# A vision tower kernel on one core: the units of the prologue put in another order on four engines, and two more weight rows centred on ScalarE

## The diff under test

No operation is added or taken away but two: the centring of weight rows 4 and 5, which GpSimd did, is done by ScalarE (`CENTRE_LAST` is 6). `parameters`, which makes the factors q of the heads, and all other units keep their code. What is new is their order on PE, ScalarE, GpSimd and VectorE up to the loop. `first_attention` no longer takes halves of `w_base` between its chunks; they stand in the list by themselves. A GpSimd wait on `tab_phase` before `table_b(2)` is gone, and the copy of the router's columns gets a function of its own.

```diff
         BY_POOL = (1, 3, 5)
-        CENTRE_LAST = 4
+        CENTRE_LAST = 6
...
@@ -527,63 +527,90 @@
             dt_transposes()
             block_sums(0)
             block_sums(1)
+            block_sums(2)
             wa_transposes(0)
             x_transposes(0)
-            block_sums(2)
+            block_sums(3)
+            pe.wait_ge(rt_in, 16)
+            pe.transpose(small[:, HALF - rt_rows:HALF], rt_stage, ident[0:rt_rows, 0:rt_rows]).then_inc(rt_t, 1)
             wa_transposes(1)
-            block_sums(3)
+            block_sums(4)
+            block_sums(5)
             wa_transposes(2)
-            block_sums(4)
             k_transposed(0)
             wa_transposes(3)
-            block_sums(5)
             block_sums(6)
             block_sums(7)
+            pe.wait_ge(kt_lo, 1)
+            wa_rows_ready(NWT // 2)
+            first_attention(0, [0])
             wa_transposes(4)
+            first_attention(0, [1])
+            first_attention(0, [2])
+            first_attention(0, [3])
             x_transposes(1)
             wa_transposes(5)
-            pe.wait_ge(kt_lo, 1)
-            wa_rows_ready(NWT // 2)
-            first_attention(0, range(0, 2))
             wa_transposes(6)
-            first_attention(0, range(2, 4))
             wa_transposes(7)
-            first_attention(0, range(4, 6))
-            pe.wait_ge(rt_in, 16)
-            pe.transpose(small[:, HALF - rt_rows:HALF], rt_stage, ident[0:rt_rows, 0:rt_rows]).then_inc(rt_t, 1)
-            x_transposes(2)
+            first_attention(0, [4])
+            first_attention(0, [5])
+            first_attention(0, [6])
             wb_half(0)
             wb_half(1)
-            first_attention(0, range(6, KC))
+            first_attention(0, [7])
+            wa_rows_ready(NWT)
+            first_attention(1, [0])
+            first_attention(1, [1])
+            first_attention(1, [2])
+            first_attention(1, [3])
+            first_attention(1, [4])
+            wb_half(2)
+            wb_half(3)
             k_transposed(1)
-            wa_rows_ready(NWT)
-            first_attention(1, range(KC), {0: 2, 2: 3, 3: 4, 4: 5, 6: 6, 7: 7})
+            x_transposes(2)
+            first_attention(1, [5])
+            wb_half(4)
+            wb_half(5)
+            first_attention(1, [6])
+            wb_half(6)
+            wb_half(7)
+            first_attention(1, [7])
             wb_half(8)
-
+            wb_half(9)
             pe.wait_ge(h2_ready, 1)
             pe.wait_ge(kt_lo, 2)
-            half = {1: 9, 2: 10, 3: 11, 4: 12, 5: 13, 6: 14}
-            for k in range(KC):
-                attention(1, k)
-                if k == KC // 2 - 1:
-                    pe.wait_ge(kt_turned, 2)
-                    h2_transposes(0, 0)
-                if k in half:
-                    wb_half(half[k])
-            wb_half(15)
+            attention(1, 0)
+            attention(1, 1)
+            pe.wait_ge(kt_turned, 2)
+            h2_transposes(0, 0)
+            wb_half(10)
+            wb_half(11)
+            attention(1, 2)
+            attention(1, 3)
             pe.wait_ge(h2t_lo, 1)
             pe.wait_ge(cat_lo, 1)
             lora_router(0)
+            wb_half(12)
+            attention(1, 4)
+            wb_half(13)
+            wb_half(14)
+            attention(1, 5)
+            attention(1, 6)
+            attention(1, 7)
+            x_transposes(3)
+            wb_half(15)
+            k_transposed(2)
             pe.wait_ge(wb_high, 2 * NWT)
             pe.wait_ge(wb_low, 2 * NWT)
-            for k in range(KC):
-                if k == KC // 2:
-                    k_transposed(2)
-                if k == KC - 3:
-                    x_transposes(3)
-                if k == KC - 2:
-                    gated_transpose(0)
-                base(0, k)
+            base(0, 0)
+            base(0, 1)
+            base(0, 2)
+            base(0, 3)
+            base(0, 4)
+            base(0, 5)
+            gated_transpose(0)
+            base(0, 6)
+            base(0, 7)
             pe.wait_ge(lorb_lo, 1)
             pe.wait_ge(hwt_lo, 1)
             experts()
...
+            q_tanh(0)
+            q_sines(0)
+            sines(0)
+            wa_centre(0)
+            exponentials(0)
+            wa_centre(1)
+            wa_centre(2)
+            wa_copies(0)
+            x_rows_twice(0)
+            wa_centre(3)
+            x_rows_twice(1)
             act.wait_ge(ldt_in, 16)
             act.activation(junk[:, 0:1], ldt[:, 0:1], ACT.Exp)
             act.wait_ge(consts_in, 16)
-            wa_centre(0)
-            x_rows_twice(0)
-            q_tanh(0)
-            exponentials(0)
-            q_sines(0)
-            sines(0)
-            wa_copies(0)
-            sines(1)
-            q_sines(1)
-            wa_centre(1)
             wa_copies(1)
-            wa_centre(2)
+            wa_centre(4)
             wa_copies(2)
-            wa_centre(3)
-            x_rows_twice(1)
-            q_tanh(1)
-            exponentials(1)
             k_high(0)
             wa_copies(3)
+            sines(1)
+            exponentials(1)
             wa_copies(4)
+            wa_centre(5)
             wa_copies(5)
+            x_rows_twice(2)
+            q_tanh(1)
             wa_copies(6)
-            x_rows_twice(2)
             wa_copies(7)
+            q_sines(1)
             wb_highs(0)
             wb_highs(1)
-            k_high(1)
-            for i in range(2, 6):
-                wb_highs(i)
             k_sum(0)
             k_deviation(0)
-            wb_highs(6)
-            wb_highs(7)
+            wb_highs(2)
+            wb_highs(3)
             act.wait_ge(lora_in, 16 * KC)
             act.wait_ge(rt_copied, 1)
             act.activation(wr[:, :, 0, :], cat_raw, ACT.Copy).then_inc(cat_hi, 1)
+            k_high(1)
+            wb_highs(4)
+            wb_highs(5)
+            exponentials(2)
+            wb_highs(6)
+            wb_highs(7)
             wb_highs(8)
-            exponentials(2)
+            wb_highs(9)
             h2_centre(0, 0)
-            wb_highs(9)
+            h2_deviation(0, 0)
+            h2_high(0)
+            sines(2)
             wb_highs(10)
-            sines(2)
+            x_rows_twice(3)
             wb_highs(11)
             wb_highs(12)
-            h2_high(0)
-            for i in range(13, 2 * NWT):
-                wb_highs(i)
             k_sum(1)
             k_deviation(1)
-            h2_deviation(0, 0)
+            wb_highs(13)
+            wb_highs(14)
+            wb_highs(15)
+            exponentials(3)
+            h2_centre(1, 1)
             act.wait_ge(lorb_in, 16)
             act.activation(lb_hi[:, :], lb_raw[:, :], ACT.Copy).then_inc(lorb_hi, 1)
-            x_rows_twice(3)
-            exp_and_sin(3)
             k_high(2)
             gated_high(0)
-            h2_centre(1, 1)
+            sines(3)
             h2_deviation(1, 1)
...
             parameters(0)
             table_b(0)
             wa_lows(1)
-            wa_centre(4)
-            wa_centre(5)
             wa_lows(3)
             wa_centre(6)
             wa_centre(7)
+            wa_lows(5)
             table_b(1)
-            wa_lows(5)
-            parameters(1)
-
             pool.wait_ge(cat_hi, 1)
             pool.tensor_tensor(wr[:, :, 1, :], cat_raw, wr[:, :, 0, :].bitcast(F), ALU.subtract).then_inc(cat_lo, 1)
-            pool.wait_ge(tab_phase, 4)
+            parameters(1)
             table_b(2)
...
+            def router_columns():
+                dve.wait_ge(rt_t, 1)
+                dve.tensor_copy(cat_raw[:, :, E * R:CAT],
+                                small[:, HALF - rt_rows:HALF].rearrange("p (e k) -> p k e", e=E)).then_inc(rt_copied, 1)
...
             dt_exponential()
+            signs()
             mask_sums(0)
-            signs()
             dec_and_turn()
+            phases(0)
+            q_arguments(0)
             wa_mask(0)
+            reciprocal_of_tanh(0)
             mask_sums(1)
-            q_arguments(0)
-            phases(0)
-            reciprocal_of_tanh(0)
-            q_arguments(1)
-            phases(1)
+            mask_sums(2)
             wa_mask(1)
-            mask_sums(2)
+            wa_mask(2)
             mask_sums(3)
+            mask_sums(4)
+            decay_b(0)
             wa_lows(0)
-            wa_mask(2)
             reciprocal_of_norm(0)
-            decay_b(0)
-            mask_sums(4)
+            mask_sums(5)
             v_factors(0)
             wa_mask(3)
+            wa_mask(4)
             table_v(0)
+            mask_sums(6)
+            mask_sums(7)
             wa_lows(2)
-            mask_sums(5)
-            wa_mask(4)
-            mask_sums(6)
+            phases(1)
             wa_mask(5)
-            mask_sums(7)
+            k_low(0)
             wa_mask(6)
-            k_low(0)
-            k_turn(0)
-            wa_mask(7)
+            q_arguments(1)
```

(47 more changed lines are left out.)

## What the kernel has to compute

```python
# x (16, 128, 64, 2); L = 1024; H = 128 heads
def _L0_tok_ref(log_dt, Lambda, W, L):            # W is x
    ...
    Wc = Wc * num * _reciprocal(den * Lam, EPS)
    P = dt_Lambda[..., None] * pos - P_max[..., None]
    K = jnp.einsum('chn,hnl->chl', Wc, jnp.exp(P))
    return K.real.astype(jnp.float32)              # (16, 128, 1024)

def _L0_attn_ref(data, weight, mask):              # 1024 x 1024, 32 x 32 blocks
    block_mask = mask.reshape(nb, BLOCK_H, kb, BLOCK_W).astype(jnp.float32).sum(axis=(1, 3)) > 0
    ...
    w_masked = weight * elem_mask.astype(weight.dtype)
    return jnp.einsum('bsk,nk->bsn', data, w_masked)

def _L0_ffn_ref(x, W_base, b_base, W_router, b_router, lora_A, lora_B):
    base_out = jnp.einsum('bsd,od->bso', x, W_base) + b_base
    weights = sparsemax(jnp.einsum('bsd,ed->bse', x, W_router) + b_router)
    h = jnp.einsum('bsd,edr->bser', x, lora_A)
    return base_out + jnp.einsum('bser,bse,ero->bso', h, weights, lora_B)

h = _L0_tok_ref(L0_tok_log_dt, L0_tok_Lambda, x, 1024)
h = h + _L0_attn_ref(_layernorm(h), L0_attn_weight, L0_attn_mask)
h = h + _L0_ffn_ref(_layernorm(h), ...)
```

## The kernel as it stood

| | before |
|---|---|
| median of 3 runs | 529.93 us (529.54 to 531.51) |
| span of the profiled execution | 527.4 us |
| PE / PEld busy | 482.6 us (91%) / 408.0 us (77%) |
| DVE busy | 410.9 us (78%) |
| ACT / POOL busy | 256.1 us (49%) / 125.7 us (24%) |
| mean granted TensorE clock | 0.982 |
| DMA | 40.82 MB, mean 77 GB/s |

### Profiler output for the unedited kernel

The page is one execution under the profiler, slowest core; times in us unless marked ns, Lnnn a source line. Parts: engine busy times, 40 slices in busy tenths (PEclk is TensorE's granted clock), DMA queues, the critical chain, the costliest instruction groups (busy, mean ns, idle before and its releaser), DMA issues.

```text
span 527.4 us, 7434 instructions
## 1 busy us (share of the span) xinstructions
PE 482.6 (91%) x2467; PEld 408.0 (77%) x2467; DVE 410.9 (78%) x866; ACT 256.1 (49%) x469; POOL 125.7 (24%) x110
## 2 busy tenths in 40 slices
PE   2256978979999999999999999999999999999995
PEld 2155757868888888888888888888888888888884
DVE  7989966898888988888888888888878888864241
ACT  3763385956463644546464636363645546223200
POOL 0577952631020303030303020110303030303020
PEclk9996989989999999999999999999999999999999
DMA  8995013022212112120304030212121120303011
GB/s 288 402 312 104 2 41 125 1 57 73 80 47 80 45 48 77 40 85 10 114 0 116 9 93 31 82 42 80 45 70 57 40 81 20 101 15 107 1 40 40
DMA packets 28763, 40.82 MB, mean 77 GB/s; under 512 B 10760, under 2 KB 21192, under 8 KB 28744
## 3 DMA queue, kind: packets, MB, share of 16 engines
q1 hardware_dynamic: 28368, 40.49, 25.3%
q10 hardware_dynamic: 376, 0.10, 0.1%
HBM read 23.80 MB, written 16.78 MB: 77 GB/s over the span
## 4 chain that ended last, share of the span: by engine, by line
PE 86%; DVE 6%; issue 2%; ACT 2%; DMA 1%; POOL 1%; SPq 0%; DVEq 0%; POOLq 0%
PE acc_b L455 36%; PE acc_a L455 33%; PE turnp L439 5%; PE small L479 4%; PE turnp L448 3%; PE small L481 1%; DMA mask_raw<-in_L_attn_mask 1%; PE acc_b L420 1%; DVE wa_raw L1015 1%; PE acc_b L399 1%; DVE mask_sum L1006 1%; PE xps L429 1%; DVE wa_lo L1023 0%; ACT L710 0%; ACT junk L708 0%
## 5 line engine op out<-in xcount | busy, mean ns | idle before, releaser
L917 POOL TENSOR_TENSOR h<-h,st 128x1024 f32<-128x1024 f32 x16 | 30.3, 1895 | 331.0 <-PE turnp L448 331.0
L455 PE MATMUL acc_a<-wa_hi,x_hi 128*128 128x512 f32 x256 | 84.3, 405 | 0.5 <-DVE h L1145 0.5
L455 PE MATMUL acc_b<-wb_hi,x_hi 128*128 128x512 f32 x256 | 84.6, 407 | 0.0
L455 PE MATMUL acc_a<-wa_lo,x_hi 128*128 128x512 f32 x256 | 81.6, 395 | 0.0
L455 PE MATMUL acc_b<-wb_lo,x_hi 128*128 128x512 f32 x256 | 81.3, 394 | 0.0
L455 PE MATMUL acc_a<-wa_hi,x_lo 128*128 128x512 f32 x256 | 81.3, 394 | 0.0
L455 PE MATMUL acc_b<-wb_hi,x_lo 128*128 128x512 f32 x256 | 80.9, 392 | 0.0
L455 PEld LDWEIGHTS acc_a<-wa_hi,x_lo 128*128 128x128 f32 x256 | 48.7, 190 | 10.5
L455 PEld LDWEIGHTS acc_a<-wa_lo,x_hi 128*128 128x128 f32 x256 | 48.9, 191 | 10.2
L455 PEld LDWEIGHTS acc_b<-wb_lo,x_hi 128*128 128x128 f32 x256 | 48.5, 190 | 10.5
L455 PEld LDWEIGHTS acc_b<-wb_hi,x_lo 128*128 128x128 f32 x256 | 48.5, 189 | 10.6
(11 more groups left out here) (201 smaller groups left out, 936.5 us busy)
## 6 DMA issues: line engine op xcount, KB each, us to landing
h<-rows_out SPq DMA_DIRECT2D x16, 512.0 KB, 3.2
out<-h SPq DMA_DIRECT2D x15, 512.0 KB
rows_out<-b_sb SPq DMA_DIRECT2D x56, 128.0 KB, 2.3
mask_raw<-in_L_attn_mask SPq DMA_DIRECT2D x8, 512.0 KB, 9.6
wa_raw<-in_L_attn_weight SPq DMA_DIRECT2D x8, 512.0 KB, 10.2
wb_raw<-in_L_ffn_W_base SPq DMA_DIRECT2D x8, 512.0 KB, 14.9
rows_out<-tmp SPq DMA_DIRECT2D x8, 128.0 KB, 2.3
xn<-in_x SPq DMA_DIRECT2D x15, 64.0 KB
```

Source lines behind the costliest of these rows:

```text
L455: return pe.matmul(cols, a, rows, start=first, stop=last)
L917: pool.tensor_tensor(h2[par][:, :], h2[par][:, :], st2[:, par, 1:2].to_broadcast([P, L]), ALU.subtract)\
```

## Expected

The prediction took TensorE as the bound from about 115 us, but not before, where the change moves waits: 529.9 - 3 - 2.5 - 2 = 522.4 us, with a range of 517.5 to 528 us.

## Timing with the edit

New time over old: 0.9935, so faster.

| | before | after |
|---|---|---|
| median | 529.54 us (5 runs, 529.30 to 531.51) | 526.38 us (5 runs, 525.62 to 527.85) |
| ratio of the times | | 0.9935, 95% interval 0.9916 to 0.9954 |
| span of the profiled execution | 527.4 us | 523.8 us |
| PE / DVE / ACT / POOL busy | 482.6 / 410.9 / 256.1 / 125.7 us | 480.9 / 410.9 / 262.4 / 122.1 us |
| ACT table loads up to 112 us | 9 | 14 |

The kernel is 3.2 us faster. The forecast was 7.5 us, and a range whose upper end is 528 us. The loop starts 4.05 us earlier and the span is 3.6 us shorter, so the difference does lie in the prologue.

What follows compares the result with a forecast made beforehand.

Steps and rivals of the forecast that it cites:

- The loop is the same, so the prologue's saving reaches the end: From about 115 us TensorE is the bound and both loops match, so prologue savings should reach the end nearly whole.
- The statistics of tile 0's K ahead of the third half row, 3 us: Before the second tile's product: most of TensorE's 3.43 us idle between 70 and 80 us should go, 3 us.
- The gates' deviation right behind its centring, 2.5 us: At the gates: the deviation no longer waits behind all half rows, cutting the gated transpose's 3.2 us wait by 2.5 us.
- The first tables and the two centrings, 2 us: Early prologue: earlier tile 0 arguments on VectorE and two centrings off GpSimd shorten the 3.9 us table wait by 2 us.
- The bound by VectorE's idle time of 2.3 us: At the first tables: busy VectorE can give no more than its own idle 2.3 us, so 2 us was taken.
- ScalarE's idle time holds the new units: ScalarE's idle time holds perhaps two or three more table loads of 1.28 us; it is busy 3.21 to 7.58 of 10 us.
- its way to a slower end: A ScalarE or VectorE unit ahead of its input stops TensorE through half banks; 534 us, slower by over 0.5% given 0.11.

Runs made afterwards that it cites:

- run 12: Not a run label: in "They did run 12 us earlier" it says that the statistics of tile 0's K started at 55.63 us instead of 67.61 us.

## Looking back

### Why the prediction was wrong in its size and right in its direction

The main cause of the measured outcome, 526.38 us for 529.54 us: the gain comes from the first part of the prologue, up to the first weight's last rows, and the second part gave next to nothing net. With the order of before in the first part and the new one in the second, the kernel took 529.55 us, a ratio of 0.9991 (0.9980 to 1.0001). Within the first part the centring of rows 4 and 5 on ScalarE is the larger piece: with it alone back on GpSimd the kernel took 528.69 us (0.9980), which is 2.4 us of the gain (1.1 to 3.6 us with both intervals). With the change GpSimd makes the low part of row 3 without a centring ahead of it, and the first product starts at 39.28 instead of 41.98 us (39.28 to 40.82 us over five profiles with this first part).

In the second part two collisions ate what the new order gave. From the start of the second tile's product to the loop the changed kernel is only 0.83 us shorter. The earlier gates gave 2.95 us there, and waits for half banks took 2.87 us back (4.30 us for 1.43 us in that product), most of it one wait of 3.56 us that the forecast had put at nothing. (One half row of the second weight, 0.36 us, had moved out of that stretch. By an estimate from the same groups of matmuls at either clock, the lower clock cost about the same in both kernels there: 1.6 us at the start of that product before, 1.5 us behind the wait of 3.56 us now.)

- **The loop is the same, so the prologue's saving reaches the end.** Right: the loop started 4.05 us earlier and the span was 3.6 us shorter.
- **The statistics of tile 0's K ahead of the third half row, 3 us.** This term was mis-sized. They did run 12 us earlier, at 55.6 us. But TensorE's idle time in front of the second tile's product fell only from 3.83 us (1.49 + 1.81 + 0.53) to 3.13 us (2.61 + 0.52), 0.7 us. The step that failed was to price the wait by the engine that had ended it before, and not to ask what stands next. Next came a half bank whose low part VectorE made only after the reciprocal of this deviation, held 2.13 us under a GpSimd subtraction, and after the reciprocal of tanh, 1.8 us. That this hold makes the wait is read from the trace; no run took it away. With the first part as before and the new second part, the second product started 0.3 us earlier than before (74.35 for 74.69 us), which also speaks for a small term. With the statistics alone back in their old place the kernel took 532.51 us, so their place matters in the new order, but for the order of the other queues around them.
- **The gates' deviation right behind its centring, 2.5 us.** The size came out in its own stretch, but in part by luck. The deviation ran 25 us earlier, and the gates started at 98.11 instead of 102.85 us, now after VectorE's own queue. But the wait, which was all that the forecast priced, fell by 1.4 us only (3.19 to 1.80 us). The gates' chain on VectorE grew from 5.80 us (102.85 to 108.65), with two operations already held by GpSimd's (1.28 and 2.13 us, 0.23 and 0.22 us when free), to 8.05 us with three held. The rest came from the clock: behind the wait the granted clock was 1.00 instead of 0.65, and the same matmuls up to the loop took 4.30 us for 5.86 us. Together that is 2.95 us. With GpSimd's operations moved ahead of the gates (the high part of the expert weight made earlier on ScalarE) the chain took 2.85 us, the wait was gone, the part from the base product to the loop took 12.69 us for 14.52 us, and the time was 525.51 us (0.9909).
- **The first tables and the two centrings, 2 us.** Right in its mechanism, and if anything too small: the wait of 3.9 us before K's matmuls is gone, they start at 30.95 instead of 33.60 us, and this first part carries the measured gain of 3.2 us. Its last rows end, and the first half row of the second weight starts, at 54.03 us for 56.90 us; other profiles of the same first part have 54.53 to 55.88 us there, so the traces alone put it at 1.0 to 2.9 us. The bound by VectorE's idle time of 2.3 us was the wrong one, since part of the gain was a GpSimd queue, which VectorE does not limit.
- **ScalarE's idle time holds the new units.** The table loads, five more (9 to 14 up to 112 us, 6.4 us), were seen, and nothing shows that they cost the sum. The step that failed here was an overlap put at nothing: a unit was put ahead of its input. The copy of tile 3's x waits 5.02 us for a load issued at 79.34 us, and TensorE then waits 3.56 us. The forecast named just this danger as its way to a slower end and then left it out of the sum. With the copy alone put behind four more half rows, the part up to the base product was 3.29 us shorter and the time was the same, 526.87 us (0.9940): TensorE came earlier to the held gates, waited 2.05 us, ran at a granted clock of 0.70 in the next four microseconds (5.89 us up to the loop for 4.30 us), and then waited 0.98 us instead of 0.18 us for tile 3's K. With this copy later and the expert weight's high part earlier the kernel took 521.47 us (0.9855).

The forecast of 522.4 us is near what the order gives once these two units stand elsewhere (521.5 us), but that is a coincidence of the sum, since the statistics gave 0.7 us of their 3 us and the first part more than its 2 us. What lies between 521.5 us and the changed kernel are two collisions that hid each other: each is worth 1.8 to 3.3 us in its own stretch, the first alone nothing in the time, and both 4.9 us by the medians (4.2 us by the ratios). What stays open: how the rest of the first part's gain, 0.5 to 1 us, is shared among its units, and whether the new first part with the old second one would be as fast.

The Trainium skill, SBUF — State Buffer, "SBUF: two separate sides", states that VectorE, when it runs in a two-port mode or has two SBUF inputs (this only against a GpSimd operation that reads SBUF), and GpSimd share a pair of ports by an exclusive lock, so that the later one waits for the whole instruction. This case's traces agree: in the changed kernel's gates the held operations (2.17, 1.44 and 2.21 us) end within 0.1 us of the ends of GpSimd's (101.52, 103.37 and 105.81 us).

### What to carry to other kernels

Before pricing a wait that a new order removes, read the next thing that the waiting engine needs and the queue that makes it; what counts is the difference between the two. Count also the granted clock behind the wait: here 1.4 us less of waiting gave 1.6 us more by the clock. Place each unit by when its input arrives, DMA issue time included, and put GpSimd's long operations where VectorE reads PSUM or makes reciprocals and reductions, not over a chain of small operations that TensorE waits for. When undoing one collision shows nothing, look for the second one behind it before calling the first harmless.

### What the runs showed of the hardware that was not expected

- The hold depends on the operands. Under GpSimd's 1.9 to 2.4 us operations a VectorE product of 128x64, a scalar_tensor_tensor and a tensor_scalar of 128x8 took 2.17, 1.44 and 2.21 us (0.22, 0.17 and 0.23 us when free); reciprocals and reductions between them took 0.16 to 0.22 us, and products that read PSUM kept their 1.22 us.
- It goes the other way too. GpSimd's sum for the tables took 3.24 us instead of 2.37 us (where tile 3's x was copied later), and its bias 3.47 us instead of 2.36 us in the changed kernel at 114.88 us.
- Small differences in TensorE's wait for the gates went with a large one in the clock behind it. After waits of 1.77, 1.80 and 1.80 us (first part as before, the changed kernel, rows 4 and 5 on GpSimd) the same matmuls up to the loop took 4.3 us each time; in the changed kernel the granted clock was 1.00. After 2.05 and 2.09 us (x copied later, K's statistics as before) they took 5.89 us at a granted clock of 0.70 and 0.66 over four microseconds, a mix of its two levels, 2.4 and 1.2 GHz. After 3.19 us, in the kernel before, they took 5.86 us at 0.65.
